# Second round of a hybrid kernel: one run of layer B, gates inside its steps, three token groups

### What does this kernel compute?

```python
x = L0_attn_a_x                                   # 32 batches x 256 tokens x 128, float32
x = x + layer_a(_layernorm(x))                    # gated scan over the tokens of a batch
x = x + ffn(_layernorm(x))                        # round 0 of the experts
x = x + layer_b(_layernorm(x), wq, wk, wv, wo)    # causal linear attention, 16 heads of 8
x = x + ffn(_layernorm(x))                        # round 1 of the experts

def ffn(x):                                       # E = 8 experts, top 2, hidden 256
    t = x * rsqrt(mean(x * x) + RMS_EPS) * norm_weight
    gate_scores, expert_idx = top_k(t @ gate_w.T, 2)
    routing_weights = softmax(gate_scores)
    # each token: sum over its two experts of weight * (gelu(t @ W1.T + B1) @ W2.T + B2)
    return x + out                                # the normed input comes back beside x

def layer_b(x):                                   # elu(.) + 1 of q and k
    S_kv, z = running sums of k v and of k        # num / den for each token, then @ wo
```

### Which lines change?

Round 0 stays in two halves, with two names of its buffers changed. In round 1 layer B runs as 32 unrolled steps. In 25 of them ScalarE norms the two tiles of a finished step, TensorE turns them and multiplies by the gate weights, and VectorE copies the logits; the last seven pairs go into the first steps of the first expert group. The tokens form groups of 16, 24 and 24 tiles instead of 32 and 32, with 24, 32 and 32 expert steps instead of 40 and 40. Group 2 is routed in layer B's steps 13 to 16, group 3 in 26 to 29, group 4 in steps 8 to 14 of group 2's experts. GpSimd scatters groups 2, 3 and 4, then gathers 2, 3 and 4; the gather of 3 stands behind the scatter of 4, since rows of group 4 lie in the gather's buffer. A third pair of DRAM lists is zeroed at the start and used.

```diff
-    E_STEPS = -(-((2 * HT * P + E * (SLOTS - 1)) // SLOTS) // E_UNROLL) * E_UNROLL
-    ROWS = E_STEPS * SLOTS
+    GROUPS = []
+    n_steps = n_tiles = 0
+    for rnd, t0, tiles, bank in ((0, 0, HT, 0), (0, HT, HT, 1), (1, 0, 16, 0), (1, 16, 24, 1), (1, 40, 24, 2)):
+        steps = -(-((2 * tiles * P + E * (SLOTS - 1)) // SLOTS) // E_UNROLL) * E_UNROLL
+        n_tiles += tiles
+        GROUPS.append(Group(rnd, t0, tiles, bank, steps, n_steps, n_tiles))
+        n_steps += steps
+    BANKS = 3
+    MAX_STEPS = max(g.steps for g in GROUPS)
+    BANK_ROWS = [SLOTS * max(g.steps for g in GROUPS if g.bank == bank) for bank in range(BANKS)]
...
+        def row_of(q, i):
+
+            if q < 2:
+                return t_rows[:, GROUPS[q].t0 + i, :]
+            if q == 2:
+                return ts[:, i // SUB, i % SUB, :]
+            if q == 3:
+                return t_rows[:, i, :]
+            return got[:, 0, 16 + i, :] if i < 16 else got[:, 1, i, :]
+
+        def group_of(t):
+
+            q = next(q for q, g in enumerate(GROUPS) if g.rnd == 1 and g.t0 <= t < g.t0 + g.tiles)
+            return q, t - GROUPS[q].t0
+
+        def pair_at(n):
+
+            if n < 5 or n in (14, 27):
+                return None
+            return n - 5 - (n > 14) - (n > 27)
...
-            for rnd in range(2):
-                for h in range(HALVES):
-                    scatter(rnd * HALVES + h, h)
-                for h in range(HALVES):
-                    gather(rnd * HALVES + h, h)
-                    if rnd == 0:
-
-                        for q in range(1 - h, PARTS):
-                            add_rows(h, q)
+            scatter(0)
+            scatter(1)
+            wait_stored(0)
+            gather(0, 0, HT)
+            add_rows(0, 1)
+            wait_stored(1)
+            gather(1, 0, PT)
+            add_rows(1, 0)
+            gather(1, PT, HT)
+            add_rows(1, 1)
+            scatter(2)
+            scatter(3)
+            scatter(4)
+            wait_stored(2)
+            gather(2, 0, GROUPS[2].tiles)
+            wait_stored(3)
+            pool.wait_ge(scattered[4], 16 * 2 * GROUPS[4].tiles)
+            gather(3, 0, GROUPS[3].tiles)
+            wait_stored(4)
+            gather(4, 0, GROUPS[4].tiles)
...
+            def turn_pair(p, bank):
+                pe.wait_ge(f_normed, p + 1)
+                wait(pe, f_turned_copied, p)
+                for j in range(2):
+                    q, i = group_of(2 * p + j)
+                    last = nc.tensor.transpose(ps[:, bank, j * P:(j + 1) * P], row_of(q, i), ident[:, :])
+                last.then_inc(f_turned, 1)
+
+            def logit_pair(p, bank, col):
+                pe.wait_ge(f_turned_copied, p + 1)
+                wait(pe, f_logits_copied, p)
+                for j in range(2):
+                    last = nc.tensor.matmul(ps[:, bank, col + j * E:col + (j + 1) * E], gx[:, p % 2, j * P:(j + 1) * P],
+                                            gT[:, 0:E], start=True, stop=True)
+                last.then_inc(f_logits_psum, 1)
...
+                if q == 2:
+                    pe.wait_ge(f_turned_copied, 25)
                 turn(0, 0)
-                run_steps(pe, E_STEPS, E_UNROLL, step)
-                down(E_STEPS - 1, 1, expert_of(E_STEPS - 1))
-
-            def layer_b(h):
-
-                scores = scores_of(h)
-                n0 = h * B_STEPS
+                if q == 2:
+
+                    for m in range(steps):
+                        step(m, m % E_UNROLL)
+                        if m == 0:
+                            pe.wait_ge(b_added, B_STEPS)
+                        if m < 8:
+                            logit_pair(24 + m, 7, 3 * P)
+                        if m < 7:
+                            turn_pair(25 + m, 6)
+                        if m == 10:
+                            count(4, 7)
+                else:
+                    run_steps(pe, steps, E_UNROLL, step)
+                down(steps - 1, 1, expert_of(steps - 1))
...
-                    more = not isinstance(n, int) or n + 1 < B_STEPS
+                    more = n + 1 < B_STEPS
                     if more:
                         project(n + 1, 1 - b)
                     turn_reciprocals(n, b, n0 + n + 2 if more else None)
@@ -778,11 +884,20 @@
                     weigh(n, b, 0)
                     if more:
                         turn_keys(n + 1, 1 - b)
+                    if n == 14:
+                        count(2, 1)
+                    if n == 27:
+                        count(3, 1)
                     weigh(n, b, 1)
+                    if pair_at(n) is not None:
+                        turn_pair(pair_at(n), 1)
                     if more:
                         states(n + 1, 1 - b)
+                    if pair_at(n - 1) is not None:
+                        logit_pair(pair_at(n - 1), 2, 416)
+                    if more:
                         denominators(n + 1, 1 - b)
-                    if not isinstance(n, int) or n + 2 < B_STEPS:
+                    if n + 2 < B_STEPS:
                         turn(n + 2, b)
                     back(n, b)
                     if more:
@@ -794,33 +909,22 @@
...
+            def norm_pair(p):
+                act.wait_ge(scaled_f, HALVES + 2 * p // SCALE_TILES + 1)
+                for j in range(2):
+                    t = 2 * p + j
+                    q, i = group_of(t)
+                    if i == 0 and q == 2:
+                        act.wait_ge(e_turned, GROUPS[2].n0)
+                    if i == 0 and q == 3:
+                        for done in (0, 1):
+                            act.wait_ge(scattered[done], 16 * 2 * GROUPS[done].tiles)
+                    if i == 0 and q == 4:
+                        act.wait_ge(combined, HALVES * CHUNKS)
+                    last = nc.scalar.activation(row_of(q, i), x[:, t, :], ACT.Identity, bias=n_bias[:, t:t + 1],
+                                                scale=n_scale[:, t:t + 1])
+                last.then_inc(f_normed, 1)
+
+            def copy_pair(p, bank):
+                act.wait_ge(f_turned, p + 1)
+                wait(act, f_logits_psum, p - 1)
+                nc.scalar.copy(gx[:, p % 2, :], ps[:, bank, 0:S]).then_inc(f_turned_copied, 1)
...
+            def scale_pairs(c):
+
+                t0, n = c * SCALE_TILES, SCALE_TILES
+                settle()
+                moments(t0, n)
+                args_f(t0, n, 0)
+                inv_roots(2 * n)
+                nc.vector.tensor_scalar(res_scale[:, t0:t0 + n], sv[:, 1, 0:n], 1.0, None, ALU.add)
+                set_bias(t0, n, res_bias, sv[:, 1, 0:n])
+                nc.vector.tensor_copy(n_scale[:, t0:t0 + n], sv[:, 1, n:2 * n])
+                set_bias(t0, n, n_bias, sv[:, 1, n:2 * n]).then_inc(scaled_f, 1)
+                dve.wait_ge(scaled_f, HALVES + c + 1)
+
+            def copy_logits(p, bank, col):
+                q, i = group_of(2 * p)
+                dve.wait_ge(f_logits_psum, p + 1)
+                nc.vector.tensor_copy(logits_of(q)[:, i:i + 2, :],
+                                      ps[:, bank, col:col + 2 * E].rearrange("p (t e) -> p t e", e=E)
+                                      ).then_inc(f_logits_copied, 1)
...
+                elif q == 2:
+
+                    scale_pairs(7)
+                    for m in range(steps):
+                        step(m, m % E_UNROLL)
+                        if m < 8:
+                            copy_logits(24 + m, 7, 3 * P)
+                        if m == 8:
+                            dve.wait_ge(f_logits_copied, PAIRS)
+                            route_first(4)
+                        if m == 9:
+                            route_second(4)
+                        if m == 10:
+                            route_counts(4, 7)
+                        if m == 12:
+                            route_bases(4)
+                        if m == 13:
+                            route_slots(4)
+                        if m == 14:
+                            route_steps(4)
+                elif q == 3:
+                    run_steps(dve, steps, E_UNROLL, step)
+                else:
+                    combine_after = {2: 0, 4: 1, 11: 2, 13: 3}
+                    for m in range(2 * E_UNROLL):
+                        step(m, m % E_UNROLL)
+                        if m in combine_after:
+                            combine(2, combine_after[m])
+                    straight(2 * E_UNROLL, steps, E_UNROLL, step)
...
+                for n in range(B_STEPS):
+                    step(n, n % 2)
+                    if n < 4:
+                        added_stats(4 + n)
+                    if n == 3:
+                        settle()
+                        scale_b(PT, PT, 2)
+                    if 6 <= n < 10:
+                        added_stats(8 + n - 6)
+                    if n == 9:
+                        settle()
+                        scale_b(2 * PT, PT, 3)
```

(121 more changed lines are left out.)

486 lines of the change are left out of this document (240 added, 246 removed).

### What did one profiled run look like?

One profiled execution on the slowest core, in us unless ns is written; L12 is line 12 of the kernel. 1 busy time (PEld: TensorE's weight loads), 2 busy tenths in 40 slices (PEclk: granted clock), 3 DMA queues, 4 the chain that ended last, 5 costly groups with the idle time before them and its releaser, 6 DMA issues. The chain is left out here.

```text
span 1038.9 us, 22644 instructions
## 1 busy us (share of the span) xinstructions
PE 782.9 (75%) x6381; PEld 585.1 (56%) x6382; DVE 590.1 (57%) x1574; ACT 518.9 (50%) x1304; POOL 578.9 (56%) x617
## 2 busy tenths in 40 slices
PE   0955852899998789899968899999659979883000
PEld 0534431799888656566645555665459969783000
DVE  6685695233345558689882877776463323444122
ACT  0334632677666456566535555664447737652000
POOL 5401777777477887789000007771037756775774
PEclk9965886899999989899985999999579989997555
DMA  9910111566565312110000001111015635555222
GB/s 263 378 45 6 51 54 51 155 189 187 154 180 158 109 39 52 52 32 0 0 1 1 2 2 47 51 52 50 1 60 180 186 122 172 166 166 156 73 71 76
DMA packets 77434, 98.40 MB, mean 95 GB/s; under 512 B 14104, under 2 KB 65200, under 8 KB 76080
## 3 DMA queue, kind: packets, MB, share of 16 engines
q1 hardware_dynamic: 57952, 60.84, 18.8%
q0 software_dynamic: 16384, 33.59, 11.0%
q10 hardware_dynamic: 3024, 3.09, 1.0%
HBM read 45.04 MB, written 52.43 MB: 94 GB/s over the span
## 5 line engine op out<-in xcount | busy, mean ns | idle before, releaser
L460 POOL DMA_INDIRECT tok_rows<-t_rows,slot x256 | 249.8, 976 | 322.3 <-DVE slot L1323 245.1
L471 POOL DMA_INDIRECT got<-exp_rows,slot x256 | 247.0, 965 | 106.2 <-issue 76.8
L633 PE MATMUL ps<-tT,w1s 128*128 128x256 f32 x640 | 172.2, 393 | 24.4 <-issue 21.1
L955 ACT ACTIVATE hT<-ps,w1s 128x256 f32<-128x256 f32 x320 | 134.1, 470 | 109.4 <-PE ps L633 108.4
L645 PEld LDWEIGHTS ps<-w2T,hT 128*128 128x128 f32 x1280 | 169.9, 194 | 9.8 <-issue 1.6
L645 PE MATMUL ps<-w2T,hT 128*128 x1280 | 171.0, 277 | 0.5
L1351 DVE TENSOR_TENSOR o_sb<-ps,b_all 128x256 f32<-128x256 f32 x160 | 67.9, 425 | 149.0 <-PE ps L645 141.5
L633 PEld LDWEIGHTS ps<-tT,w1s 128*128 128x128 f32 x640 | 112.7, 197 | 37.5 <-issue 23.1
L1428 DVE TENSOR_TENSOR t_rows<-ps,causal 128x1024 f32<-128x1024 f32 x96 | 114.5, 1220 | 24.0 <-PE ps L733 22.5
L733 PE MATMUL ps<-qx,qk 32*128 32x512 f32 x512 | 104.5, 662 | 11.3 <-DVE t_rows L1428 11.3
L1343 DVE COPY w1s<-w1T 128x258 f32 x160 | 54.2, 339 | 68.9 <-issue 63.4
(11 more groups left out here) (177 smaller groups left out, 1123.1 us busy)
## 6 DMA issues: line engine op xcount, KB each, us to landing
ts<-tok_rows SPq DMA_DIRECT2D x160, 128.0 KB
exp_rows<-o_sb SPq DMA_DIRECT2D x160, 128.0 KB
tok_rows<-got SPq DMA_DIRECT2D x10, 1024.0 KB, 11.5
tok_rows<-t_rows,slot POOLq DMA_INDIRECT x256, 2.2
got<-exp_rows,slot POOLq DMA_INDIRECT x256, 2.5
out_x<-x SPq DMA_DIRECT2D x8, 512.0 KB, 3.3
got<-in_L_ffn_w ACTq DMA_DIRECT2D x1, 1024.0 KB, 13.3
b_all<-in_L_ffn_b ACTq DMA_DIRECT2D x1, 512.0 KB, 5.6
```

The source lines that it names most:

```text
L460: pool.indirect_dma_start(tok_rows[h], bass.IndirectOffsetOnAxis(ap=slot[:, k, h, t:t + 1], axis=0), t_rows[:, h, t, :], None).then_inc(sc ...
L471: pool.indirect_dma_start(got[:, k, t, :], None, exp_rows[h], bass.IndirectOffsetOnAxis(ap=slot[:, k, h, t:t + 1], axis=0)).then_inc(gathe ...
L633: last = nc.tensor.matmul(ps[:, 2 + b, c * SLOTS:(c + 1) * SLOTS], w1s[:, j, c * P:(c + 1) * P], tT[:, b, :], start=True, stop=True)
L955: last = nc.scalar.activation(hT[:, b, c, :], ps[:, 2 + b, c * SLOTS:(c + 1) * SLOTS], ACT.Gelu, bias=w1s[:, j, HID + c:HID + c + 1])
```

### What were the times without the change?

| | us |
|---|---|
| median of 3 runs | 1035.52 (1031.71 to 1039.59) |
| profiled execution, its own time | 1040.62 |
| its span | 1038.9 |
| PE, PEld busy | 782.9, 585.1 |
| DVE, ACT, POOL busy | 590.1, 518.9, 578.9 |

### What did the forecast say?

It took layer B as TensorE's stage, ending at 722 us; 276 more for experts, last gathers and storing (GpSimd alone about the same) gave 998, and 1001 with the difference between span and time; range 978 to 1023.

### Did it help?

Slower: a run takes 4.7% more time than it did.

The changed kernel takes 1082.57 us (1079.05 to 1083.71, 4 runs) where the kernel before takes 1033.62 in the runs beside it: a ratio of 1.0468, 95% interval 1.0400 to 1.0536. It is slower, where faster was forecast. Its profiled execution has a span of 1080.4 us, 41.5 more than the profiled one of before. The medians lie 49 apart, for the profiled execution of before took 1040.62 us, 7 more than its median.

What follows compares the result with a forecast made beforehand.

Steps and rivals of the forecast that it cites:

- Layer B with the gates inside: Layer B's 32 steps at 9.7 us, plus 38 us for gate work of 25 pairs, ending at about 722 instead of 733.
- the 10 us of stalls: In layer B, routing and coefficients on VectorE were estimated to add 10 us of stalls.
- The pairs: In layer B's steps, two turns of 290 ns each and two narrow products at 250 ns: 1.1 us a step, 28 in all.
- the granted clock of 0.96: TensorE in layer B, busy 77.5 us in 83 at this clock before; the basis for taking 9.7 us a step.
- Behind layer B: Experts and gathers after layer B: 276 us, where 306 ran before (38 gate stage, 177 experts, 91 gather).
- The first group of experts: The first 24 expert steps behind layer B, with gates inside: 65 us.
- The last group: The last 32 expert steps, at 1.95 up to 2.3 us where gathers run along: 70 us.
- GpSimd's third scatter: Behind layer B, it can start 42 us in; 176 transfers at 1.25 us are 220, giving about the same total.
- The two gate stages: Stages of 38 to 39 us after each half of layer B, both removed, work for 25 of 32 pairs entering layer B.
- The strongest way to end slower: In-step chains lengthen each of 32 steps by 2.5 us instead of 1.2, gathers queue behind the third scatter: about 1045 us.

### Why was the prediction wrong?

The prediction was 1001 us in a range of 978 to 1023, with faster at 0.87; measured were 1082.57. The main cause is that the change puts chains of dependent small VectorE operations between the steps of layer B, above all the coefficients of the gates' norms, eight tiles at a time. With six of those computations replaced by copies the kernel took 1043.97 us, and with GpSimd's simultaneous adds narrowed to 4 of 128 columns as well 1030.57, where the kernel before took 1033.91. These two leave out 52.0 us, more than the whole loss of 49; up to some 10 of them are coefficients that the kernel before computes as well, at its gate stages. Not left out in either run are two more chains that the change moves between steps, behind 9 and 19: the coefficients of layer B's own norms for its second half, which the first gate stage of before computed along. Their intervals are 15.8 and 14.8 us, 11 over plain ones.

**Layer B with the gates inside was to cost 38 us more, 28 for the pairs on TensorE and 10 for stalls from routing and coefficients on VectorE.** This is the step that failed: the 10 us of stalls. The divide is a VectorE operation that occurs once in each of the 32 steps, and its starts give the step times. Fifteen of the 31 intervals are longer than 10 us and sum to 242.6, where at the 9.9 of a step with a pair of gates and no chain they would be 148.5: stalls of 94 us. About 20 us of such stalls were in the old layer B too, outside its gate stage, so the change adds some 74. The pairs cost 0.7 us a step, 9.9 against 9.2, some 17 us, less than forecast. The 10 us had no working behind it; the forecast looked at TensorE (busy 77.5 of 83 us) and did not ask where VectorE stands in the step. VectorE's idle time, 23 of those 83 us, is no room for a chain between steps. It lies in fixed places, in front of the divide and in front of the masks, and every step is a ring: VectorE's masking of the scores releases TensorE's products with them, and these the divide. With 20 unused dependent operations (4.2 us) behind each of six steps the kernel took 33.0 us more, 5.5 for each; with the same 20 in front of the divide in these steps it took 13.4 more, 2.2 for each. The change has its chains in the first place.

**Layer B was taken at the granted clock of 0.96 that it had before.** With the chains the clock is part of the price, and the forecast had nothing for it. In plain steps it is 1.00. Behind a wait of 2.47 us for the masks it is 0.50 from 652 to 658 us, and the same work takes TensorE 13.3 us in that step where a plain step takes 9.9. Of the 5.9 us that this step is longer, 2.5 are the wait and 3.4 the slower work. The wait does not always bring the loss: with the 20 operations in front of the divides, a step with a wait of 2.28 us (step 13) kept a clock of 1.00. The Trainium skill, page "TensorE: Matmul & The Clock Gate", section "What's actually happening", says that the array's clock passes at half rate by default and that activity releases it; the two levels in this trace agree.

**GpSimd's adds.** The prediction did not have them at all. The kernel before has them too, but the change also makes GpSimd add the first four chunks of round 0's second half before it gathers the rest, so that they begin at 416 us and not at 456. Now one chain of coefficients for layer B's own norms, which was there before, and a new one for the gates run while GpSimd multiplies and adds rows, and a link of 0.17 us then takes up to 1.12 (one 2.7). The two steps took 23.1 and 24.2 us; with the adds narrow they took 15.9 and 15.7. The narrow adds made the changed kernel 22.6 us shorter, and the kernel before only 3.7.

**Behind layer B 276 us were forecast instead of 306.** The direction was right, but the gain of 30 us was 12: from the last divide to the end 299.3 us against 311.1. The first group of experts, with gates of seven tile pairs and the last group's routing inside, took 73 us for 24 steps instead of 65; its first eight steps took 3.9 us each, and by the waits in the trace the turned pair, its product, VectorE's copy and the next step wait for one another. The last group took 80 us for 32 steps, not 70. GpSimd's third scatter began at 846, 61 us behind the start of the experts at 785 instead of 42. This is read from the trace alone; no run varied the groups.

**The two gate stages were to go.** Right: they held 39 and 38 us, and the interval of 44.4 us between two divides, which held the first of them, has no counterpart after the change.

**The strongest way to end slower** was named rightly, longer steps by the chains, but at 2.5 us a step, 1045 us, and with a chance of slower of 0.05. The steps had a mean of 12.8 us (397.4 over 31 intervals), 3.6 more than a plain one of 9.2.

The sums have small slips that decide nothing: 372 + 32 x 9.7 + 38 is 720, not 722, and 79 us for 40 steps are 1.98 a step, not 1.95.

How much the routing chains in layer B cost was not taken apart by a run of its own. With coefficients copied and adds narrow, the four intervals with routing are still 14.1, 14.8, 16.2 and 17.4 us, some 23 us over 9.9. Why a wait of 2.3 to 2.5 us is followed by the low clock in most steps and not in all stays open.

### What carries over to other kernels?

A chain of small dependent operations is to be costed by links times interval (20 x 0.21 us here), and then by where the engine stands waiting in the loop, not by its idle share. Move it to the place in the step where the engine waits anyway, or make it rarer and wider: in the old gate stage one chain of 5.8 us served the gates of 32 tiles and layer B's norms of the other 32, and between steps one of about 4 us serves 8 tiles. Where the chain holds up TensorE, count the wait and, about as large again in these traces, the slower clock behind it. And when work is moved in time, or an unrelated engine's order is changed with it, look at what runs beside it at the new time: here GpSimd's adds beside VectorE's links.

### What did the runs show of the hardware?

- A VectorE operation of 16 columns with both inputs in SBUF went from 0.17 us to 0.96 to 1.12 us beside GpSimd's element-wise operations of 1.0 to 1.3 us, and was back at 0.17 when these were made 4 columns wide.
- A TensorE wait of 2.5 us cost 5.9: behind it the granted clock was 0.50 for 6 us, and the step's work took 13.3 us instead of 9.9. In the six steps with 20 added operations, waits of 2.7 to 3.5 us were followed by 1.8 to 3.5 us of such loss.
- The size of a link hardly matters at this width: 128x8 and 128x16 both take 0.16 to 0.17 us, one every 0.21; at 128x96, in the kernel before, it is 0.26, one every 0.29.
